# Triangular inverses as two 64x64 diagonal blocks on two row halves, with VectorE's 32x32 transposition

### What is the reference?

```python
def step(S, inp):                       # layer 0, per head, over 128 steps
    rt, dt, kt, vt, at, bt = inp
    sa = jnp.einsum('bhij,bhj->bhi', S, at)
    S = S * dt[:, :, None, :] + sa[..., None] * bt[:, :, None, :] + vt[..., None] * kt[:, :, None, :]
    y = jnp.einsum('bhij,bhj->bhi', S, rt)
    return (S, y)
...
xn = _layernorm(x, axis=-1)
x = x + _L0_attn_ref(xn, ...) + _L0_ffn_ref(xn, ...)
xn = _layernorm(x, axis=-1)
x = x + _L1_attn_ref(xn, ...) + _L1_ffn_ref(xn, ...)
return x
```

### Which lines change?

The inverse is built up to level 32 as its two 64x64 diagonal blocks, in a tile `own` of 128 x 64 for each unit: the first block on partitions 0 to 63, the second on 64 to 127. Both products are two 64x64 products, one on each row half. The transposition up to level 32 is one VectorE instruction over the eight units, which turns each 32x32 block in its place. ScalarE now copies V out of PSUM without a mask, and VectorE writes the product D through a predicate. At level 64 the first diagonal block is turned on TensorE, V and D are one 64x64 product for each unit, and ScalarE copies the diagonal blocks into the whole inverse. The cost of an inverse step, by which the weave places it, becomes 9, and a level has two steps in place of three.

```diff
     if kind == "inv":
-        return 8 if arg[2] == "T" or arg[1] >= 32 else 16
+        return 9
...
-        return [("inv", T, n, k) for n in LEVELS[1:] for k in "TVD"]
+        return [("inv", T, n, k) for n in LEVELS[1:] for k in "VD"]
...
-        inv = chain_view(NU // 2, P)
+        inv = chain_view(NU // 2, HALF)
...
# ScalarE, after V
+                    copy(V[r, us, :].rearrange("p u t -> p (u t)"), bank(f"inv{T}_{n}V")[r, :], f"inv{T}_{n}V")
+                    if n == HALF:
+                        act.wait_ge(*is_taken(f"inv{T}_{n // 2}D"))
+                        act.wait_ge(*made(f"inv_whole{T}", 1))
+                        for h in range(2):
+                            r, at = own_half(h)
+                            act.activation(invT[r, us, at], own[r, us, :], ACT.Copy).then_inc(*makes(f"inv_whole{T}"))
...
# VectorE, at V
-                    if n < 32:
-                        dve.tensor_tensor(V[:, us, :], src, level_mask[:, LEVELS.index(n), :].unsqueeze(1).broadcast_to([P, 8, HALF]), ALU.mult).then_inc(*takes(name))
...
+                    if n > LEVELS[1]:
+                        dve.wait_ge(*is_taken(f"inv{T}_{n // 2}D"))
+                    else:
+                        dve.wait_ge(*made(f"inv_start{T}", 2))
+                        if T:
+                            dve.wait_ge(*is_filled(f"inv{T - 1}_{LEVELS[-1]}D"))
+                    dve.transpose(inv[:].rearrange("p u t -> p (u t)"), own[:, us, :].rearrange("p u t -> p (u t)")).then_inc(*makes("inv_turned"))
...
# VectorE, at D
-                    if n < 32:
-                        v = second(invT[:, us, :], n)
-                        dve.tensor_tensor(v, v, bank(name)[:].rearrange("p (u g t) -> p u g t", u=8, t=n), ALU.add).then_inc(*takes(name))
...
+                    mask = own_mask[:, LEVELS.index(n), :].bitcast(I32).rearrange("p (g t) -> p g t", t=n).unsqueeze(1)
+                    settle(dve)
+                    dve.copy_predicated(second(own[:, us, :], n), mask.broadcast_to([P, 8, HALF // (2 * n), n]),
+                                        second(bank(name)[:].rearrange("p (u t) -> p u t", u=8), n)).then_inc(*takes(name))
...
# TensorE
                     for i, u in enumerate(us):
-                        dst, second_half = bank(name)[:, cols(i, HALF)], halves(invT[:, u, :], n)[:, :, 1, :]
...
-                        if n < 32:
-                            ins = mm(dst, A[:, u, 3, :], second_half) if k == "V" else mm(dst, inv[:, i, :], V[:, u, :])
+                        if n < HALF:
+                            for r in (rows(0), rows(1)):
+                                lhsT, rhs = (A[r, u, 3, r], own[r, u, :]) if k == "V" else (inv[r, i, :], V[r, u, :])
+                                ins = mm(bank(name)[r, cols(i, HALF)], lhsT, rhs)
+                        elif k == "D":
+                            ins = mm(bank(name)[rows(0), cols(i, HALF)], inv[rows(0), i, :], V[rows(0), u, :])
+                        else:
+                            ins = mm(bank(name)[rows(0), cols(i, HALF)], A[rows(1), u, 3, rows(0)], own[rows(1), u, :])
+                            turned_own = pe.transpose(bank(f"inv{T}_{n}T")[rows(0), cols(i, HALF)], own[rows(0), u, :], ident[rows(0), rows(0)])
```

More of the change, by code:

```diff
@@ L312, in banks_of @@
         T, n, k = arg
-        return [f"inv{T}_{n}{k}{q}" for q in range(2)] if k == "T" else [f"inv{T}_{n}{k}"]
+        return [f"inv{T}_{n}{way}" for way in ("VT" if (n, k) == (HALF, "V") else k)]
     if kind == "turn":
@@ L459, in build @@
         late_mask = sb("late_mask", [P, MASKED_LEVELS, HALF])
+        own_mask = sb("own_mask", [P, len(LEVELS) - 1, HALF // 2])
+        own_ident = sb("own_ident", [P, HALF])
         expert_no = sb("expert_no", [P, NE])
@@ L502, in build @@
         invT = xd_tensor[:, 0:NU * P].rearrange("p (u t) -> p u t", u=NU)
-        V = xd_tensor[:, NU * P:NU * P + NU * HALF].rearrange("p (u t) -> p u t", u=NU)
-        V32 = xd_tensor[:, NU * P + NU * HALF:NU * P + 2 * NU * HALF].rearrange("p (u t) -> p u t", u=NU)
+        V, own = (xd_tensor[:, at:at + NU * HALF].rearrange("p (u t) -> p u t", u=NU) for at in (NU * P, NU * P + NU * HALF))
         sizes = [NC * P, FTOK, 2 * FTOK, NC * P, NC * P, NC * P, FTOK]
@@ L672, in gn_scale, with own_half @@
             eng.tensor_tensor(ym, ym, z_add[:, lo:hi, :], ALU.add).then_inc(*makes("z_ready"))
-        def inv_blocks(n):
-            return [(slice(2 * n * g, 2 * n * g + n), slice(n * g, n * g + n)) for g in range(P // (2 * n))] if n >= 32 else []
+        def own_half(h):
+            return rows(h), cols(h, HALF)
         W_SLOTS = W_parts.shape[1]
@@ L743, in second_half_masks @@
             def second_half_masks():
+                for h in range(2):
+                    r, at = own_half(h)
+                    link(pool.tensor_copy(own_mask[r], level_mask[r, 0:len(LEVELS) - 1, cols(h, HALF // 2)]))
+                    link(pool.tensor_copy(own_ident[r], ident[r, at]))
                 for m, L in enumerate(LEVELS[:MASKED_LEVELS]):
@@ L865, in step @@
                     T = arg[0]
-                    v = invT[:, 8 * T:8 * T + 8, :].rearrange("p u (g h) -> p u g h", h=2)[:, :, :, 0]
-                    i = ident[:].rearrange("p (g h) -> p g h", h=2)[:, :, 0].unsqueeze(1).broadcast_to([P, 8, HALF])
+                    us = slice(8 * T, 8 * T + 8)
                     pool.wait_ge(*is_taken("g1"))
                     pool.wait_ge(*is_taken("v1"))
-                    pool.tensor_copy(v, i).then_inc(*makes(f"inv_start{T}"))
-                    if T == 0:
-                        pool.memset(V32, 0.0).then_inc(*makes("V32_clear"))
+                    i = own_ident[:].rearrange("p (g h) -> p g h", h=2)[:, :, 0].unsqueeze(1).broadcast_to([P, 8, HALF // 2])
+                    pool.tensor_copy(own[:, us, :].rearrange("p u (g h) -> p u g h", h=2)[:, :, :, 0], i).then_inc(*makes(f"inv_start{T}"))
+                    pool.memset(invT[:, us, 0:HALF], 0.0).then_inc(*makes(f"inv_whole{T}"))
             for s in steps:
@@ L981, in step @@
                         late_level(arg[0], g)
-                if kind == "inv" and arg[2] == "T":
+                if kind == "inv" and arg[2] == "V":
                     T, n, _ = arg
[L985 to L991, removed]
+                    us, r = slice(8 * T, 8 * T + 8), slice(0, HALF if n == HALF else P)
+                    copy(V[r, us, :].rearrange("p u t -> p (u t)"), bank(f"inv{T}_{n}V")[r, :], f"inv{T}_{n}V")
+                    if n == HALF:
+                        act.wait_ge(*is_taken(f"inv{T}_{n // 2}D"))
+                        act.wait_ge(*made(f"inv_whole{T}", 1))
+                        for h in range(2):
+                            r, at = own_half(h)
+                            act.activation(invT[r, us, at], own[r, us, :], ACT.Copy).then_inc(*makes(f"inv_whole{T}"))
                 if kind == "turn":
                     T = arg[0]
-                    act.wait_ge(*made("inv_base", T + 1))
+                    act.wait_ge(*made("inv_base", 2 * (T + 1)))
                     for q in range(2):
@@ L1292, in step @@
                     dve.wait_ge(*is_filled("v1"))
[L1293 to L1297, removed]
+                    us = slice(8 * T, 8 * T + 8)
+                    odd = [own[rows(h), us, :].rearrange("p u (g h) -> p u g h", h=2)[:, :, :, 1] for h in range(2)]
+                    dve.wait_ge(consts, 1)
+                    for h, v in enumerate(odd):
+                        r, at = own_half(h)
+                        a = A[r, us, 3, at].rearrange("p u (g h) -> p u g h", h=2)[:, :, :, 1]
+                        dve.tensor_tensor(v, a, own_mask[r, 0, :].unsqueeze(1).broadcast_to([HALF, 8, HALF // 2]), ALU.mult).then_inc(*makes("inv_base"))
+                    i = own_ident[:].rearrange("p (g h) -> p g h", h=2)[:, :, 1].unsqueeze(1).broadcast_to([P, 8, HALF // 2])
+                    dve.wait_ge(*made("inv_base", 2 * T + 2))
+                    v = own[:, us, :].rearrange("p u (g h) -> p u g h", h=2)[:, :, :, 1]
                     dve.tensor_tensor(v, v, i, ALU.add).then_inc(*makes(f"inv_start{T}"))
@@ L1301, in step @@
                     T, n, _ = arg
-                    name = f"inv{T}_{n}V"
                     us = slice(8 * T, 8 * T + 8)
-                    dve.wait_ge(*is_filled(name))
-                    src = bank(name)[:].rearrange("p (u t) -> p u t", u=8)
-                    if n < 32:
-                        dve.tensor_tensor(V[:, us, :], src, level_mask[:, LEVELS.index(n), :].unsqueeze(1).broadcast_to([P, 8, HALF]), ALU.mult).then_inc(*takes(name))
+                    if n == HALF:
+                        name = f"inv{T}_{n}T"
+                        dve.wait_ge(*is_filled(name))
+                        dve.tensor_copy(inv[0:HALF].rearrange("p u t -> p (u t)"), bank(name)[0:HALF, :]).then_inc(*takes(name))
                         return
[L1309 to L1312, removed]
+                    if n > LEVELS[1]:
```

(42 more changed lines are left out.)

### What does the profiler show before the change?

One profiled execution on the slowest core, in us unless ns is written; L12 is line 12 of the kernel. 1 busy time (PEld: TensorE's weight loads), 2 busy tenths in 40 slices (PEclk: granted clock), 3 DMA queues, 4 the chain that ended last, 5 costly groups with the idle time before them and its releaser, 6 DMA issues. The chain is left out here.

```text
span 358.5 us, 7327 instructions; the slowest of 8 cores (353.9 to 358.5 us)
## 1 busy us (share of the span) xinstructions
PE 335.5 (94%) x2666; PEld 269.4 (75%) x2666; DVE 199.3 (56%) x507; ACT 132.8 (37%) x307; POOL 101.6 (28%) x150
## 2 busy tenths in 40 slices
PE   6799998998999999899999999899999999999995
PEld 5235653676877978799988878788788887888885
DVE  4735868768894765543233362536545646554463
ACT  2357622762320214443212021264554434343221
POOL 7286552226030211273000004043222232222320
PEclk9999999999995899999999995589999999999999
DMA  7900000000000000000000004370000000000000
GB/s 183 314 5 3 1 0 2 2 2 0 2 2 1 2 0 2 2 3 2 0 3 2 0 3 174 100 253 1 3 2 1 3 2 0 16 2 2 1 2 15
DMA packets 3074, 9.94 MB, mean 28 GB/s; under 512 B 224, under 2 KB 1760, under 8 KB 2784
## 3 DMA queue, kind: packets, MB, share of 16 engines
q1 hardware_dynamic: 3040, 9.48, 8.2%
HBM read 9.22 MB, written 0.26 MB: 26 GB/s over the span
## 5 line engine op out<-in xcount | busy, mean ns | idle before, releaser
L1500 PE MATMUL bank<-experts,hid 128*128 128x128 f32 (+1 forms) x416 | 65.4, 299 | 0.8 <-DVE A_layer L1469 0.8
L1500 PEld LDWEIGHTS bank<-experts,hid 128*128 128x128 f32 (+1 forms) x416 | 54.5, 196 | 10.2 <-issue 4.7
L1500 PE MATMUL bank<-x_parts,F_parts 128*128 128x256 f32 (+1 forms) x270 | 54.1, 332 | 0.9 <-DVE hid L1450 0.9
L1500 PEld LDWEIGHTS bank<-x_parts,F_parts 128*128 128x128 f32 x270 | 38.1, 195 | 5.1 <-issue 2.9
L896 ACT ACTIVATE mix_chain<-bank 128x512 f32<-128x512 f32 (+1 forms) x49 | 21.4, 476 | 53.4 <-PE bank L1500 36.4
L1434 DVE TENSOR_REDUCE neg_max<-bank 128x2 f32<-128x256 f32 x32 | 13.6, 423 | 42.4 <-PE bank L1500 42.4
L1070 ACT ACTIVATE A_layer<-bank,neg_max 128x128 f32<-128x128 f32 x64 | 20.0, 365 | 43.4 <-DVE neg_max L1434 43.4
L855 POOL CAST F_parts<-mix_chain 128x512 fp32r<-128x512 f32 x12 | 7.3, 609 | 99.2 <-DMA mix_chain<-in_F 52.3
L1077 ACT ACTIVATE act<-bank 128x512 f32<-128x512 f32 x36 | 21.5, 598 | 20.9 <-PE bank L1500 20.7
L1178 DVE COPY_PREDICATED A_layer<-level_mask,bank 128x512 f32<-128x512 int32 (+1 forms) x30 | 22.6, 827 | 7.8 <-PE bank L1500 5.7
L1450 DVE SCALAR_TENSOR_TENSOR hid<-act,bank 128x512 f32<-128x512 f32 x36 | 24.5, 679 | 1.7 <-ACT act L1077 1.5
(11 more groups left out here) (231 smaller groups left out, 585.0 us busy)
## 6 DMA issues: line engine op xcount, KB each, us to landing
experts<-in_W SPq DMA_DIRECT2D x3, 768.0 KB, 12.9
experts<-in_F SPq DMA_DIRECT2D x1, 2304.0 KB, 10.7
mix_chain<-in_F SPq DMA_DIRECT2D x1, 1024.0 KB, 5.8
pack_proj<-in_pack_proj SPq DMA_DIRECT2D x1, 804.0 KB, 9.1
xd_inv<-in_F SPq DMA_DIRECT2D x1, 768.0 KB, 4.2
x_tile<-in_x SPq DMA_DIRECT2D x2, 256.0 KB, 3.9
mix_chain<-in_F SPq DMA_DIRECT2D x1, 512.0 KB, 3.6
pack_mix<-in_pack_mix SPq DMA_DIRECT2D x1, 485.0 KB, 7.4
```

The source lines that it names most:

```text
L1500: return pe.matmul(dst, lhsT, rhs, start=start, stop=stop, skip_group_check=onto)
```

### How long did it take before?

| What | Value |
|---|---|
| median of 3 runs | 361.71 us (360.22 to 362.01) |
| the profiled execution's own time | 360.3 us |
| span of its slowest core (all cores 353.9 to 358.5) | 358.5 us |
| TensorE matmul busy | 335.5 us (94%) |
| TensorE weight load busy (overlaps) | 269.4 us (75%) |
| VectorE busy | 199.3 us (56%) |
| ScalarE busy | 132.8 us (37%) |
| GpSimd busy | 101.6 us (28%) |

### Did it help?

Change in run time: +2.1%.

The changed kernel took 372.37 us (median of six executions, 368.56 to 373.95) against 361.86 us before: a ratio of 1.0208 with an interval of 1.0155 to 1.0261. The forecast was 346 us. The ratio rests on three of the six, in which the two dies agree; the low clock is in these too (0.883 to 0.901 on the cores of the one that took 369.59 us), so it is the kernel's own.

The account below looks back on a forecast made before the run. TensorE was taken to set the pace in both inverses until the inverse's own chain limits. About 23 us leave TensorE, 15 to 16 us arrive, giving 346 us from 361.86 us, range 337 to 356.

Parts of the forecast that it names:

- the two diagonal corners overlap: Levels 2 to 16 of the inverse: a product takes about 1.15 us, saving 2.7 us a level, 22 us in all.
- VectorE's passes are no dearer than before: Inverse levels: VectorE keeps two passes, a transposition replacing the mask; the masked copy takes about 0.7 us, as before.
- a level's chain needs at least some 4 us: Each inverse level chains product 1.4, ScalarE copy 0.63, product 1.4, masked copy 0.7 us; six levels need 24 us at least.
- 15 to 16 of 23 us arrive: Both inverses: about 23 us leave TensorE, but the chain and in-order queue let only 15 to 16 us reach the end.
- level 64 saves half a microsecond a tile: Last level of each inverse: TensorE saves half a microsecond a tile; level 32 saves about nothing.
- TensorE time taken out comes off at a fixed clock: In both inverses TensorE sets the pace, so time taken out, about 23 us, should count until the chain limits.
- Its way to a slower kernel: Corners do not overlap, products take 2.3 us, 4 us leave TensorE, VectorE adds 1 us per level: near 367 us; slower 0.04.

### Why the forecast of 346 us was wrong

**The main cause.** The change put eight 64x64 products and eight 64x64 transpositions in turns at level 64 of each inverse. In the second inverse TensorE's granted clock fell from 1.00 to 0.50 at or right behind that stretch, 3.42 us with three instructions in each 0.43 us, on seven of eight cores, and on the slowest it stayed there from about 176 to 255 us. With the same instructions in another order, the products first and then the transpositions, and nothing else altered, the clock stayed at 1.00 for some 20 us longer, was low for only some 24 us (196 to 220 us on the slowest core), and the kernel took 346.62 us against 363.25 us before (ratio 0.9546, 0.9506 to 0.9586), where the change as given stands at a ratio of 1.0208. A low stretch of some 20 us is in the kernel before too (215 to 235 us on its slowest core): the turns brought the fall forward and made the stretch long. The two ratios differ by 0.066, some 24 us of 363; the shorter level 64 is 2 x (3.42 - 1.64) = 3.6 us of it, and the rest, some 20 us, goes with the clock. An estimate from the mean clocks of the slowest cores agrees in size: (1 - 0.875) x 369.9 = 46 us of full clock were withheld from the change, (1 - 0.946) x 345.0 = 19 us from the reordered kernel, part of it while TensorE waited. Within one execution of the changed kernel the core whose clock fell only at about 208 us took 343.8 us and the slowest 369.9 us.

**It is the turns at level 64, not the small products of the lower levels.** Those 64x64 products are in the reordered kernel too. And the kernel before, given the turns at level 64 with products on 64 rows and nothing else of the change, took 388.85 us (ratio 1.0725), with the clock at 0.50 right behind the second inverse on six cores. Nor is it the length of the stretch, or turns of every kind: with a full-height product of 256 columns added to each turn, the stretch grew to 8.03 us, the clock stayed at 1.00 behind it on all cores for some 20 us, and the kernel took 359.96 us, less than the 372.37 us without that useless work. Nor do the turns always bring the fall: on the core that took 343.8 us they lasted 3.43 us, and the clock stayed at 1.00 for some 30 us more.

**Where the gaps come from.** In turns, a pair takes 0.43 us; apart, eight products take 1.14 us and eight transpositions 0.63 us; and with the transposition written as an ordinary product with the identity, in turns on the same partitions, all of it takes 1.08 us and the kernel 344.45 us. So TensorE pays at each turn between a transposition and a product of this size. The Trainium skill, "TensorEngine Tiling (Array Packing)", Key Properties, says that a change of tiling mode drains TensorE. Its Restrictions and Gotchas say that column tiling excludes the fp32 transpose mode. If the 64-column products run as column tiles, which no run shows, a drain at each turn would follow; the traces agree with that, 0.43 us against 0.22 us for a pair without turns (1.77 us over eight).

**The steps, one by one.**

- That the two diagonal corners overlap, so that 32 instructions of 64x64 take about 1.15 us: right, 1.15 us.
- That VectorE's passes are no dearer than before: right. The 32x32 transposition of 128x512 takes 0.70 us, as the mask it replaces (0.69), and the masked copy 0.43 us.
- That a level's chain needs at least some 4 us and that 15 to 16 of 23 us arrive: about right in size where the clock holds. 363.25 - 346.62 = 16.6 us arrive in the reordered kernel. The chain was not tested by itself: a level took 5.1 us in the second inverse (from the V product of level 2 at 148.11 us to that of level 4 at 153.18 us), with the filler woven in and TensorE busy throughout. Nor were the 23 us measured by themselves.
- That level 64 saves half a microsecond a tile: this step failed. The transpositions and V products took 1.09 + 1.15 us one after the other before, and 3.42 us in turns; all of one kind and then all of the other they take 1.14 + 0.63 us, and the half microsecond would have been there. The diff shows the two in one loop; the forecast priced each as if it ran alone.
- That TensorE time taken out comes off at a fixed clock: this step failed too, and it is the dearer one, some 20 us. The forecast had no term for the clock, though a stretch at 0.76 stood in the rows that it quoted. Its way to a slower kernel, corners that do not overlap, was not what happened.

**What stays open.** No run isolates what kept the clock at half for some 78 us, while TensorE was busy 20.00 of 20 us in much of it, nor why one or two cores escape the early fall. What brings on the later low stretch, which nearly every core of every kernel here has, the kernel before included, is open as well. Whether the transpositions themselves or the gaps lower the clock was not separated: writing the transpositions as products took away both. With 128-row products the turns lowered the clock right behind the first inverse and not right behind the second, and why the place differs is open.

### What carries over to other kernels?

Keep small transpositions and small products apart, all of one kind and then all of the other, or write a small transposition as a product with the identity; here that decided between 372 and 345 us. In a timeline, look for places where TensorE is "busy" throughout but its count of instructions drops (32 in 4 us beside 85), and read the granted clock behind them before any engine's busy time. A stretch of a few microseconds can cost far more than its length (3.42 us here, with some 20 us lost to the clock), since the low clock can outlast it by many times.

### What did the runs show of the hardware?

- Turns between 64x64 fp32 transpositions and 64x64 products cost 0.43 us a pair; with each kind in a row of its own a pair's share is 0.22 us, and with the transposition written as a product with the identity it is 0.135 us (1.08 us over eight).
- The stretch with the same durations, 0.33 us for a product of two instructions, was followed by 1.00 right behind the second inverse on all eight cores when the product used 128 rows, and by 0.50 on six when it used 64. Behind the first inverse the 128-row turns too were followed by a fall, on six cores.
- Once at 0.50 the clock outlasted a 3.42 us stretch by some 78 us on the slowest core, with TensorE counted as busy 20.00 of 20 us from 180 to 200 and from 200 to 220 us.
- 64x64 products on the two diagonal corners overlap: 32 instructions in 1.15 us, as against 16 in 1.14 us on one corner.
